# A two-stage convolution kernel with an indirect gather: all loops written out, with constant waits

## The diff under test

All loops of the five engines become Python loops, so that every instruction stands in the program once for each time that it runs and every wait has a constant. The helper that put an increment behind a wait is gone. Waits that a later or earlier wait of the same engine implies are left out: among them POOL's wait for the sums of DVE ahead of each tap, four waits of PE per chunk, and one in every scaling chunk of DVE.

```diff
-        def held(eng, who, s, v):
-
-            eng.wait_ge(s, v)
-            eng.sem_inc(tick[who], 1)
...
-                held(pool, "pool", rec_out[0], b * REC_SLOT + (REC_SLOT + 16))
...
-                with pool.Fori(0, NCH // 2) as two:
+                pool.wait_ge(rec_out[0], b * REC_SLOT + (REC_SLOT + 16))
...
+                for two in range(0, NCH // 2):
                     for i in range(2):
                         q = b * NCH + two * 2 + i
-                        held(pool, "pool", ixu_done, q + 1)
+                        pool.wait_ge(ixu_done, q + 1)
                         for k in range(KK):
-
-                            held(pool, "pool", summed, q * KK + (k + 1))
                             if k in THROTTLE:
-                                held(pool, "pool", tap_mm, q * GROUPS + THROTTLE[k])
+                                pool.wait_ge(tap_mm, q * GROUPS + THROTTLE[k])
...
-            with pool.Fori(0, B) as b:
+            for b in range(0, B):
                 image(b)
...
             def taps(n, s, j, buf=0):
-                held(pe, "pe", xh_done, n * NCH + (NCH + 2))
-                held(pe, "pe", kernel_dve, n * KERNEL_STEPS + KERNEL_STEPS)
-                if not is_first(n) or s > 1:
-                    held(pe, "pe", mished, n * NCH + s * 2 + (j - 1) - 2 * pairs_back(n))
+                if s == 0 and j == 0:
+                    pe.wait_ge(xh_done, n * NCH + (NCH + 2))
+                if n == 0 and s > 1:
+                    pe.wait_ge(mished, s * 2 + (j - 3))
...
             def transposes(q, p):
                 pe.wait_ge(summed, q * KK + (KK + min(2 * p + 2, KK)))
-                pe.wait_ge(tap_done, q * COPIES + (2 if p == 0 else p + 1))
...
             def product(b, g, p):
-                if p == 0:
-                    held(pe, "pe", zs_done, q + 1)
-                if p == PAIRS:
-                    held(pe, "pe", cat_done, (b + 1) * NCH)
...
             def indices(q):
-                held(act, "act", gathered[KK - 1], (q - 1) * (16 * TILES))
...
             def add_corners(q, k):
-                if half == 0:
-                    held(dve, "dve", tap_mm, q * GROUPS + (p + 1))
...
                 if lo == 0:
-                    held(dve, "dve", math, b * MATH_STEPS + MATH_STEPS)
-                    held(dve, "dve", scaled, q * KK)
+                    if g == 0:
+                        dve.wait_ge(math, b * MATH_STEPS + MATH_STEPS)
                     dve.tensor_copy(wgt_ps[:, 0:KK * TILES * 4], ...).then_inc(wgt_done, 1)
-                    held(dve, "dve", wgt_done, q + 1)
+                    dve.wait_ge(wgt_done, q + 1)
...
-                with dve.Fori(1, 4) as g:
+                for g in range(1, 4):
                     group(b, g, PLAN_BLOCK0, sample, steps)
...
-            with dve.Fori(0, B - 2) as b:
+            for b in range(0, B - 2):
                 image(b, True, True)
```

More of the change, by code:

```diff
@@ L201, in build @@
         set_dve, set_pe, set_act = sem("set_dve"), sem("set_pe"), sem("set_act")
-        tick_pe, tick_act, tick_dve, tick_pool = sem("tick_pe"), sem("tick_act"), sem("tick_dve"), sem("tick_pool")
         x_in = [sem("x_in_lower"), sem("x_in_upper")]
@@ L222, in build @@
         zs_done, oc_done, oc_out = sem("zs_done"), sem("oc_done"), sem("oc_out")
-        tick = {"pe": tick_pe, "act": tick_act, "dve": tick_dve, "pool": tick_pool}
-        def held(eng, who, s, v):
-            eng.wait_ge(s, v)
-            eng.sem_inc(tick[who], 1)
         WEIGHTS = {
@@ L251, in hidden_ps @@
             return (z_ps, tap_ps[0])[j] if isinstance(n, int) and n == 1 else (xh_ps, yo_ps)[j]
-        def pairs_back(n):
-            return 1 if is_first(n) else 0
         def inner(buf, lo, hi, r0, c0):
@@ L305, in _ @@
             store_last(0)
-            with sp.Fori(0, NCH // 2) as s:
+            for s in range(0, NCH // 2):
                 store_chunks(0, s)
@@ L313, in image @@
                     load_x(b + 2, 1)
-                with sp.Fori(0, 4) as g:
+                for g in range(0, 4):
                     store_out(b, g)
@@ L328, in image @@
                     load_x(b + 2, 0)
-            with sp.Fori(0, B - 2) as b:
+            for b in range(0, B - 2):
                 image(b, True, True)
@@ L347, in image @@
             def image(b):
-                held(pool, "pool", rec_out[0], b * REC_SLOT + (REC_SLOT + 16))
-                held(pool, "pool", rec_out[1], b * REC_SLOT + (REC_SLOT + 16))
-                held(pool, "pool", last_out, b * 16 + 32)
-                with pool.Fori(0, NCH // 2) as two:
+                pool.wait_ge(rec_out[0], b * REC_SLOT + (REC_SLOT + 16))
+                pool.wait_ge(rec_out[1], b * REC_SLOT + (REC_SLOT + 16))
+                pool.wait_ge(last_out, b * 16 + 32)
+                for two in range(0, NCH // 2):
                     for i in range(2):
                         q = b * NCH + two * 2 + i
-                        held(pool, "pool", ixu_done, q + 1)
+                        pool.wait_ge(ixu_done, q + 1)
                         for k in range(KK):
-                            held(pool, "pool", summed, q * KK + (k + 1))
                             if k in THROTTLE:
-                                held(pool, "pool", tap_mm, q * GROUPS + THROTTLE[k])
+                                pool.wait_ge(tap_mm, q * GROUPS + THROTTLE[k])
                             for t in range(TILES):
@@ L403, in banks_free @@
             def banks_free(n):
[L405 to L408, removed]
+                pe.wait_ge(x1_done, n * NCH + 1)
+                pe.wait_ge(rec_done, n * NCH + 1)
+                pe.wait_ge(px_done, n * NCH + 1)
             def hidden(n, s):
-                if isinstance(n, int) and n == 1:
-                    held(pe, "pe", set_dve, 1)
-                else:
+                if s == 0 and n == 1:
+                    pe.wait_ge(set_dve, 1)
+                elif s == 0 and n > 1:
                     banks_free(n)
@@ L418, in hidden @@
                     pe.wait_ge(n0_done, q + 2)
-                    held(pe, "pe", xh_done, q + 1)
+                    pe.wait_ge(xh_done, q + 1)
                     pe.matmul(hidden_ps(n, j)[:, :], w_in[C:, :], n0[C:, j, :], start=True, stop=True).then_inc(xh_mm, 1)
             def taps(n, s, j, buf=0):
-                held(pe, "pe", xh_done, n * NCH + (NCH + 2))
-                held(pe, "pe", kernel_dve, n * KERNEL_STEPS + KERNEL_STEPS)
-                if not is_first(n) or s > 1:
-                    held(pe, "pe", mished, n * NCH + s * 2 + (j - 1) - 2 * pairs_back(n))
+                if s == 0 and j == 0:
+                    pe.wait_ge(xh_done, n * NCH + (NCH + 2))
+                if n == 0 and s > 1:
+                    pe.wait_ge(mished, s * 2 + (j - 3))
                 for k in range(PE_TAPS):
@@ L438, in project @@
                     pe.wait_ge(mished, q + 1)
-                    pe.wait_ge(x1_done, n * NCH + s * 2 + 1)
+                    if n == 0 and s > 0:
+                        pe.wait_ge(x1_done, s * 2 + 1)
                     pe.matmul((xh_ps, yo_ps)[j][:, :], w_out[:, :], mish[buf][:, j, :], start=True, stop=True).then_inc(yo_mm, 1)
@@ L450, in last_row @@
             def last_row(n):
-                held(pe, "pe", np_done, n * 2 + 2)
+                pe.wait_ge(np_done, n * 2 + 2)
                 for t in range(2):
@@ L459, in to_table @@
                 if c == 0 and kernels_of is not None:
-                    held(pe, "pe", kernel_dve, kernels_of * KERNEL_STEPS + 7)
-                pe.wait_ge(np_done, n * 2 + 2)
+                    pe.wait_ge(kernel_dve, kernels_of * KERNEL_STEPS + 7)
+                if c == 0:
+                    pe.wait_ge(np_done, n * 2 + 2)
                 pe.wait_ge(rec_done, q + 1)
@@ L467, in offsets @@
             def offsets(n, c, j, lo=0, hi=6):
-                if lo == 0:
-                    held(pe, "pe", om_act, n * NCH + c + 1)
                 for i in range(lo, hi):
@@ L477, in to_pixels @@
             def to_pixels(n, s):
[L479 to L482, removed]
+                pe.wait_ge(om_done, n * NCH + s * 2 + 2)
                 for t in range(2 * TILES):
@@ L489, in first_pixels @@
                 if c == 0:
-                    held(pe, "pe", last_rec, n + 1)
-                held(pe, "pe", om_done, n * NCH + c + 1)
-                held(pe, "pe", px_done, n * NCH + c + 1)
+                    pe.wait_ge(last_rec, n + 1)
+                pe.wait_ge(om_done, n * NCH + c + 1)
+                pe.wait_ge(px_done, n * NCH + c + 1)
                 for t in range(TILES):
@@ L592, in image @@
                 group(b, 0, PLAN_FIRST, sample, steps)
-                with pe.Fori(1, 4) as g:
+                for g in range(1, 4):
                     group(b, g, PLAN_BLOCK0, sample, steps)
@@ L598, in _ @@
             banks_free(1)
-            with pe.Fori(0, B - 2) as b:
+            for b in range(0, B - 2):
                 image(b, True, True)
```

(63 more changed lines are left out.)

## What the kernel has to compute

```python
x = x + _L0_conv_ref(_gn(x), ...)   # 1x1 conv to 128 channels, a depthwise 3x3 conv whose kernel
                                    # is made per image, y * tanh(softplus(y)), 1x1 conv back
x = x + _L1_conv_ref(_gn(x), ...)   # deformable 3x3 conv: offsets and masks from a 3x3 conv
# inside _L1_conv_ref
val = gather(iy0, ix0) * (wy0 * wx0)[:, None] + gather(iy0, ix0 + 1) * (wy0 * wx1)[:, None] \
    + gather(iy0 + 1, ix0) * (wy1 * wx0)[:, None] + gather(iy0 + 1, ix0 + 1) * (wy1 * wx1)[:, None]
val = val * mask[:, None]
xd = jnp.einsum('bikhw,oik->bohw', val, w_def.reshape(C2, c, KK))
cat = jnp.concatenate([xd, offset, mask], axis=1)
z = jnp.einsum('bihw,oi->bohw', cat, w_1x1[:, :, 0, 0]) + b_1x1[None, :, None, None]
return jax.nn.silu(z * inv[None, :, None, None] + (bn_beta - bn_mean * inv)[None, :, None, None])
```

## The kernel as it stood

| what | value |
|---|---|
| time of the profiled execution | 6882.38 us |
| its span | 6880.5 us |
| busy PE / DVE / ACT / POOL | 3607.4 / 4582.4 / 1712.9 / 4387.8 us (52 / 67 / 25 / 64%) |
| instructions | 49514 |
| mean granted TensorE clock | 0.684 |
| chain that ended last | issue 34%, DVE 27%, unknown queue 17%, POOL 9%, PE 6% |
| instruction queue q14 | 162 packets, 1.33 MB |

### Profiler output for the unedited kernel

One profiled execution on the slowest core, in us unless ns is written; L12 is line 12 of the kernel. 1 busy time (PEld: TensorE's weight loads), 2 busy tenths in 40 slices (PEclk: granted clock), 3 DMA queues, 4 the chain that ended last, 5 costly groups with the idle time before them and its releaser, 6 DMA issues.

```text
span 6880.5 us, 49514 instructions
## 1 busy us (share of the span) xinstructions
PE 3607.4 (52%) x8714; PEld 1336.7 (19%) x8714; DVE 4582.4 (67%) x4399; ACT 1712.9 (25%) x2557; POOL 4387.8 (64%) x4614
## 2 busy tenths in 40 slices
PE   7545555554655546455455555546545464554423
PEld 3111121221221112121121212212211121211100
DVE  4576767767677666767757677666776667677555
ACT  3222222222222222232222222222222222322100
POOL 1466666666666666666666666666666666666666
PEclk8666666676776667676667666767676676766655
DMA  3234333333333333333343333333333333333332
GB/s 81 66 96 114 95 103 106 101 112 91 104 110 99 109 94 110 99 106 108 94 115 95 102 106 101 112 91 105 108 98 110 95 108 101 106 102 95 105 95 89
DMA packets 306884, 695.02 MB, mean 101 GB/s; under 512 B 79156, under 2 KB 148564, under 8 KB 304532
## 3 DMA queue, kind: packets, MB, share of 16 engines
q0 software_dynamic: 221184, 604.27, 29.7%
q1 hardware_dynamic: 85526, 89.22, 5.0%
HBM read 639.06 MB, written 54.12 MB: 101 GB/s over the span
## 4 chain that ended last, share of the span: by engine, by line
issue 34%; DVE 27%; another core or an unknown queue 17%; POOL 9%; PE 6%; DVEq 3%; ACT 1%; DMA 1%; POOLq 0%; SPq 0%; ACTq 0%
DVE gat L989 10%; POOL gat L362 9%; DVE pairs L974 7%; DVE single L974 2%; PE z_ps L514 1%; DMA gat<-patch_table,ixu 1%; DVE xb L897 1%; PE om_ps L472 1%; PE tap_ps L502 1%; PE xh_ps L420 1%; DVE uc L882 1%; DVE tr_ps L873 1%; DVE uc L888 1%; PE yo_ps L472 1%
## 5 line engine op out<-in xcount | busy, mean ns | idle before, releaser
L362 POOL DMA_INDIRECT gat<-patch_table,ixu x4608 | 4380.2, 951 | 2472.8 <-issue 1463.3
L974 DVE TENSOR_REDUCE pairs<-gat 128x256 f32<-128x1024 f32 x1024 | 1938.9, 1893 | 7.7 <-issue 7.7
L989 DVE TENSOR_TENSOR gat<-gat,wgt_ps 128x1024 f32<-128x1024 f32 x1152 | 1395.5, 1214 | 532.2 <-DMA gat<-patch_table,ixu 458.2
L502 PE MATMUL tap_ps<-ident,pairs 128*128 128x128 f32 x2048 | 482.3, 378 | 1799.5 <-DVE pairs L974 1040.8
L514 PE MATMUL z_ps<-val,w_pair 128*64 128x512 f32 x1024 | 908.1, 986 | 509.3 <-ACT val L726 416.3
L726 ACT ACTIVATE val<-tap_ps 128x512 f32<-128x512 f32 x512 | 302.4, 596 | 2501.1 <-remote 1403.4
L502 PEld LDWEIGHTS tap_ps<-ident,pairs 128*128 128x128 f32 x2048 | 317.9, 189 | 2221.8 <-DVE pairs L974 1122.5
L472 PE MATMUL om_ps<-np,w_om 128*41 128x512 f32 x768 | 397.1, 673 | 0.0
L472 PE MATMUL yo_ps<-np,w_om 128*41 128x512 f32 x768 | 345.9, 600 | 1.9 <-issue 1.9
L430 PE MATMUL tr_ps<-xh,diag 128*128 (+1 forms) x744 | 336.7, 602 | 3.2 <-issue 1.6
L430 PE MATMUL om_ps<-xh,diag 128*128 (+1 forms) x744 | 330.8, 592 | 1.0 <-issue 1.0
(11 more groups left out here) (184 smaller groups left out, 3672.8 us busy)
## 6 DMA issues: line engine op xcount, KB each, us to landing
gat<-patch_table,ixu POOLq DMA_INDIRECT x4608
xb<-in_x SPq DMA_DIRECT2D x32, 1024.0 KB
patch_table<-rec SPq DMA_DIRECT2D x128, 256.0 KB
out<-oc SPq DMA_DIRECT2D x128, 128.0 KB
patch_table<-np SPq DMA_DIRECT2D x2, 1072.5 KB
patch_table<-rec_l SPq DMA_DIRECT2D x16, 97.0 KB
kg_w<-in_kg_w SPq DMA_DIRECT2D x1, 576.0 KB
grid<-in_grid SPq DMA_DIRECT2D x1, 288.0 KB
```

Of the source, the lines that this page charges most:

```text
L362: pool.indirect_dma_start(gat[:, k, t * 2 * REC:(t + 1) * 2 * REC], None, table_rows, bass.IndirectOffsetOnAxis(ixu[:, i, k, t:t + 1], 0)) ...
L502: m = pe.transpose(tap_ps[p % 2][:, t * 128:(t + 1) * 128], pairs[:, p, t, :] if p < PAIRS else single[:, t, :], ident[:, :])
L974: dve.tensor_reduce(total, gat[:, k, :].rearrange("p (t d c) -> p t c d", t=TILES, d=4), mybir.AxisListType.X, ALU.add).then_inc(summed, 1)
L989: dve.tensor_tensor(patch, patch, wk.unsqueeze(2).to_broadcast([128, TILES * 4, C]), ALU.mult).then_inc(scaled, 1)
```

## Measured

The edit saved 1.6% of the run time.

The changed kernel takes 6774.79 us (median of 8 runs, 6763.46 to 6783.87); the kernel before took 6882.44 us in 8 runs on the same chip. The ratio is 0.9842, with a 95% interval of 0.9831 to 0.9853: 107.6 us less, where 69 us were forecast.

What follows compares the result with a forecast made beforehand. The prediction took a ring of POOL, DVE and PE to bound the kernel, POOL nearest its limit. From 6884 us it subtracted 38 us for the image loop's return and 32 us for waits, giving 6814; it predicted 6815 us, between 6700 and 6885.

Steps and rivals of the forecast that it cites:

- POOL's pace of 1.25 us per gather is the floor and stays: POOL's gathers: 951 ns each plus another 0.30 us, so 4608 need about 5,760 us of the span, unchanged.
- the increments behind POOL's waits cost nothing: POOL's gathers inside a tap keep the same pace where no wait stands, so removing increments there gains nothing.
- the stops are PE's, DVE's and ACT's and stay as they are: POOL's stalls, some 1,000 us, mostly released by other engines (719.9 us in 161), whose order the change leaves.
- most of them about 4.5 us long: Claimed length of most of POOL's stalls, within some 1,000 us in all.
- the jump of the image loop costs 38 us: DVE ahead of a chunk's opening copy: 13 stops of 3.05 us, 39.7 us, nearly all counted as saved.
- DVE works without a gap behind such a stop: DVE after the image loop's jump: no gap follows, so nearly all the idle time was counted, 38 us.
- waits on the ring are worth 0.25 us a chunk, 32 us: Waits on DVE, PE and ACT: if 0.25 us lie on the ring in each of 128 chunks, 32 us saved.
- straight code would be loaded in time: Instruction loading: expected ahead of need; otherwise 195 us added, about 7,040 us, thought unlikely; chance of slower 0.11.

## Looking back

### Why the forecast direction was right and its size too small

The kernel is a ring: POOL gathers the rows of a tap, DVE scales and sums them, PE transposes the sums, and only then may POOL gather again.

**The main cause.** POOL's stopped gathers start sooner after the semaphore that releases them. POOL stops about 190 times for the transposes of PE. In the kernel before the wait for PE was an instruction of its own, and the gather behind it started 0.80 us after PE's increment; in the changed kernel, where no other wait stands beside it, the gather carries the wait and starts 0.26 us after it (0.68 us at the first tap of a chunk, where the wait for the indices is still there). As an estimate from the counts of before, 107 stops x 0.116 us and 83 stops x 0.537 us make 57 us of the 107.6 us. With POOL's implied waits alone (the nine per chunk for DVE's sums) left out of a kernel that had its loops written out and its increments removed, the ratio to the kernel before went from 0.9917 to 0.9850. With all of them kept and only put in another order, so that the gather carries the wait for PE, it went to 0.9798. The next largest piece is the opening: the first chunk on DVE opens 20.9 us sooner than before, and POOL's stop ahead of the second chunk is 40.7 us instead of 58.6.

**That POOL's pace of 1.25 us per gather is the floor and stays** was right. The spaces inside a tap are 0.30 us before and after, and the gathers took 951 and 953 ns.

**That the increments behind POOL's waits cost nothing, and that the stops are PE's, DVE's and ACT's and stay as they are** is the step that failed. It was read from gathers that did not stop, where the space is 0.30 us with a wait or without. A wait costs where the engine really stops, by the time from the release to the start. The increments by themselves moved that time by only 0.01 to 0.04 us once the loops were written out; what counted was whether the gather carried the wait for PE. The stops themselves are made by the other engines, and most of each stayed (ahead of chunks 3 to 5 of an image 6.9 us before and 6.5 us after), but the last 0.8 us of each was POOL's own, and on the ring. This term was missing from the sum. The stops were also not "most of them about 4.5 us long": that is the mean of 719.9 us in 161, and of the 200 stops over 1 us behind the first gather only 57 lay between 4 and 5 us.

**That the jump of the image loop costs 38 us** was too much. DVE's 13 stops, 39.7 us in all, did vanish. With the image loop taken two images at a time, 20.6 us of these stops went and the kernel got faster by 5.8 us (ratio 0.9991, interval 0.9982 to 1.0001). That DVE works without a gap behind such a stop was read from one image; most of the delay did not reach the end of the kernel. Where it is made up was not traced. All loops written out together gave 0.46%, 33.6 us, near the 38 us by accident: the computing ahead of the waits fell too. In the trace of that kernel the residual's additions on DVE start 0.14 us instead of 0.39 and 0.33 us after their release, and the copies of the transposed taps on ACT 0.02 us instead of 0.10.

**That waits on the ring are worth 0.25 us a chunk, 32 us**, was the right kind of term, put on the wrong engines and too small. Increments and implied waits together gave 1.12% (0.9954 to 0.9842), about 76 us, and the larger part of it lies on POOL (0.67%), which that term did not name: DVE, PE and ACT were named instead, and their implied waits gave 0.15%, 0.08% and 0.15%, none of them clear of its interval.

**That straight code would be loaded in time** was right. The instruction queues moved 1.92 MB instead of 1.53 MB (the forecast feared about three times as much), no stop behind a jump is left on DVE, and the loops written out alone made the kernel faster. The Trainium skill, Runtime: NRT & Kernel Launch, section "Instruction fetch mechanics", says that fetching goes ahead in sequence and that a taken branch out of the loaded window has to wait for its target. The trace agrees: 3.05 us on average behind each of the 13 jumps of the image loop on DVE, and none where no jump is left.

**What stays open.** The first chunk opens 20.9 us sooner than before (219.2 instead of 240.1 us). With loops and increments out it opened at 235.7 us, 4.3 us sooner, and with the implied waits left out on one engine another 5 to 8 us sooner. But with all waits kept and only POOL's order turned it opened at 230.9 us, 4.9 us sooner as well, on another chip; so part of these steps may be the chips', and which wait carries the shift was not separated. The increments were not left out with the loops kept, and the kernel with loops and increments out and all waits kept was run on one chip only, another one than the kernels it is set against here. It is also open where the increments' 0.37% arises: on POOL they account for some 3 us of 24 (103 stops x 0.009 us and 67 x 0.035 us).

### What to carry to other kernels

Look for the engine that really stops on the ring (the loop of engines that wait for each other), and see to it that the wait which ends last is carried by the instruction that is to start. With several waits ahead of one instruction this kernel's build let it carry the one written first, so write the last releaser first; here that alone was worth 1.2%, more than leaving the other waits out. The changed kernel does not use this at the first tap of a chunk, where the wait for the indices is written first; as an estimate, turning it would give another 104 stops x (0.680 - 0.257) us = 44 us, which was not run. On POOL here a wait that was already over cost nothing at a place where the engine ran on, but it could take the better place from the wait that matters.

### What the runs showed of the hardware

**PE's increments can come many microseconds after its last matmul in the profile.** At the start of the changed kernel PE does two groups of six f32 matmuls (each stands in the trace as two, so x12), and ACT waits for each. First PE's lines, then ACT's (start us, us, instruction, idle us before):

```profile
155.84 5.35 PE L456 MATMUL om_ps<-np,w_om 128*41 128x512 f32 x12
161.03 5.31 PE L456 MATMUL yo_ps<-np,w_om 128*41 128x512 f32 x12
```

```profile
161.76 0.68 ACT L660 ACTIVATE omc<-om_ps,vec 32x512 f32<-32x512 f32 x1 [4.85 <-PE om_ps L456]
...
182.03 0.68 ACT L660 ACTIVATE omc<-yo_ps,vec 32x512 f32<-32x512 f32 x1 [18.14 <-remote]
```

The first group is released 0.57 us after its recorded end, the second 15.7 us after it (166.34 to 182.03; the increment itself is in the trace at 182.01). From 166.34 us to the increment PE, DVE and ACT do nothing, and the granted clock falls from 1.00 to a mean of 0.66. The busy time in three stretches (PE, PEld, DVE, ACT, POOL, then the granted clock, the DMA share and GB/s):

```profile
150.00:160.00 10.00, 7.79 (x21) 2.12 (x20) 3.23 (x15) 3.02 (x5) 7.59 (x8) 0.98 0.34 105
160.00:166.00 6.00, 6.00 (x15) 1.52 (x13) 0.64 (x3) 2.08 (x3) 4.58 (x5) 1.00 0.33 102
166.00:182.00 16.00, 0.34 (x1) 0.00 (x0) 0.00 (x0) 0.00 (x0) 12.04 (x14) 0.66 0.34 103
```

Of the increments that can be matched to their matmul, all of the some 50 up to 140 us, before the first gather, came within 0.02 us of the recorded end; of about 1,100 after 145 us, some 400 came over 1 us late (the count shifts a little with the way of matching). The kernel before shows the same (none of 50, then some 430 of about 1,000). Of POOL's stops at the first tap of a chunk whose increment the trace holds, 87 of 107 before and 93 of 104 after were ended by such a late one. Late ones were seen only while gathers were being issued, but nothing was run that would show a link, and a recorded end on PE is not measured: the Trainium skill, Perfetto Trace Analysis, section "Tensor Engine Instruction (MATMUL, LD_WEIGHTS)", calls it an estimate. The cause stays open.

**Chips differ by more than most steps of this study.** The same kernel before took 6882, 6915, 6928, 6939 and 6945 us on five chips, 0.9% from lowest to highest, so each run was set against the kernel before on its own chip.
